# A three-phase graph network kernel: order of the store queue at the end of the second phase, place of the mask work, and the split of m in four pieces

### What does this kernel compute?

```python
def _L0_gnn_ref(x, edge_index, edge_attr, W1, b1, W2, b2, Ws, bs, Wn, bn):   # phase 0
    h = jax.nn.relu(edge_attr @ W1.T + b1)
    w = h @ W2.T + b2
    agg = jax.ops.segment_sum(w * x[src], dst, num_segments=x.shape[0])
    return jax.nn.relu(x @ Ws.T + bs + agg @ Wn.T + bn)

def _sage_pool_layer(x, src, dst, Wp, bp, Ws, Wn, b, n_nodes):               # phases 1 and 2
    m = jax.nn.relu(x @ Wp + bp)
    msgs = m[src]
    agg = jax.ops.segment_max(msgs, dst, num_segments=n_nodes)
    agg = jnp.where(jnp.isfinite(agg), agg, 0.0)
    return x @ Ws + agg @ Wn + b

# x: 12500 x 96, 200000 edges sorted by dst, edge_attr 200000 x 17, all float32
x = _layernorm(x + _L0_gnn_ref(x, edge_index, edge_attr_17, ...))
h = _l2norm(relu(_sage_pool_layer(x, ..., Wp1, bp1, Ws1, Wn1, b1)))
h = _l2norm(_sage_pool_layer(h, ..., Wp2, bp2, Ws2, Wn2, b2))
x = _layernorm(x + h)
```

### What does the change do?

There are three parts. On the queue, at the end of the second phase only: the loads of masks and of the indices of the third phase, which stood ahead of the last row stores and the aggregate load, now come behind them, as does one load of a part of m; and the store of the split m of iteration J - 2 moves from unit 2 to unit 3. In the last iteration of the second phase ScalarE makes three chunks of masks later, behind its copies for the nodes and for the last rows. In every iteration of the second phase but the first, TensorE does the first half of the node products one cell earlier and the last cell between the halves. VectorE's split of m, four operations of the same size in a row in unit 1, becomes one operation in each of four places: two in unit 1 and two in unit 2. The arithmetic is the same.

```diff
--- before.py
+++ after.py
@@ -1324,6 +1324,13 @@
                                  xrel_tab[bass.ds(J * ND + i, 1), 2:2 + XS].rearrange("a (c q) -> q (a c)", c=XT), allow_slow_non_contiguous=True
                                  ).then_inc(xrel_loaded, 16)
 
+            def load_ahead(J, u):
+
+                for p in unit_chunks(u):
+                    g = (J + turn) * CHUNKS + p + ABUF + LBUF
+                    if g < 2 * BT * CHUNKS:
+                        load_low(g)
+
             def body_max(J, u):
                 last, later = is_int(J, BT - 1), not is_int(J, 0)
                 more = not (last and ph == 2)
@@ -1338,10 +1345,8 @@
                     load_sums(J - 1)
                 if u == 0:
                     load_passes(J)
-                for p in unit_chunks(u):
-                    g = (J + turn) * CHUNKS + p + ABUF + LBUF
-                    if g < 2 * BT * CHUNKS:
-                        load_low(g)
+                if not (last and ph == 1 and u == U):
+                    load_ahead(J, u)
                 if u < U and more:
 
                     for g in range(B_NG):
@@ -1353,10 +1358,10 @@
                         store_rows(J * K + (i - ND), rows_x[:, i, :])
                 if u > 0:
                     store_rows(J * K + (u - 1), rows_out[:, (u - 1) % 2, :])
-                if u == 2 and ph == 1 and not (is_int(J, 0) or is_int(J, 1)):
+                if u == U - 1 and ph == 1 and not (is_int(J, 0) or is_int(J, 1)):
                     store_parts(J - 2)
                 if u == U:
-                    if more:
+                    if more and not (last and ph == 1):
                         sp.wait_ge(x_gathered, J * (16 * ND * XT) + 16 * ND * XT * (turn + 1))
                         load_places(ahead)
                         sp.wait_ge(x_keep_ready, J + (turn + 1))
@@ -1370,9 +1375,6 @@
                     store_rows(BNB - 1, rows_out[:, 1, :])
                 else:
                     load_nodes(BNC - 1)
-                    if ph == 1:
-                        sp.wait_ge(m3_stored, 16 * (node_base + BNC - 2) + 16)
-                        next_parts(3)
                     for i in range(ND):
                         store_rows(BNB - ND + i, rows_x[:, i, :])
 
@@ -1384,9 +1386,16 @@
                     store_places(NX - 2, (NX - 2) % 2)
                     store_low(NX - 1)
                     store_places(NX - 1, (NX - 1) % 2)
+                if ph == 1:
+                    sp.wait_ge(m3_stored, 16 * (node_base + BNC - 2) + 16)
+                    next_parts(3)
+                    load_ahead(BT - 1, U)
                 if ph < 2:
                     store_parts(BNC - 2)
                 store_nodes(BNC - 1)
+                if ph == 1:
+                    load_places(0)
+                    load_runs(0)
                 if ph == 0:
                     for g in range(LBUF, LBUF + 2):
                         load_low(g)
@@ -1503,13 +1512,15 @@
                     mm = pe.transpose(ps_t[c // 4][0:D, (c % 4) * P:(c % 4 + 1) * P], node_new[:, c, :], ident[:, :])
                 mm.then_inc(nodeT_ready, 1)
 
-            def nodes_used(j):
+            def nodes_used(j, first=0, last=None):
                 pe.wait_ge(nodeT_copied, j + (node_base + 1))
-                for c in range(b_size(j)):
+                if first:
+                    pe.wait_ge(half_copied, j + 1)
+                for c in range(b_size(j))[first:last]:
                     at = c if ph == 0 else c % 4
                     mm = nc.tensor.matmul(ms_banks(ph, j)[at // 2][:, (at % 2) * 2 * D:(at % 2 + 1) * 2 * D],
                                           nodeT[:, c * P:(c + 1) * P], wpsa_sb[:, ph, :], start=True, stop=True)
-                    if ph == 1 and c == 3:
+                    if ph == 1 and c == 3 and last is None:
                         mm.then_inc(ms_ready, 1)
                         pe.wait_ge(half_copied, j + 1)
                 mm.then_inc(ms_ready, 1)
@@ -1611,11 +1622,11 @@
                 else:
                     low_parts(d)
 
-            def dense(J, u, part, of=ph):
+            def dense(J, u, part, of=ph, first=0, last=None):
 
                 turn = (of - 1) * BT
                 unit = J * CELLS + turn * CELLS
-                for cell in cells_of(u, part):
+                for cell in cells_of(u, part)[first:last]:
                     if cell == CELLS - 1:
                         pe.wait_ge(cell_done, unit + (cell - 1))
                     elif cell >= 4:
@@ -1737,14 +1748,17 @@
                 if u == U and later and ph == 1:
                     pe.wait_ge(o_used, J + node_base)
                     nodes_turned(J - 1)
-                if parts:
+                if u == U and later and ph == 1:
+                    dense(J, u, 3, ph, 0, 2)
+                    nodes_used(J - 1, 0, 4)
+                    dense(J, u, 3, ph, 2, None)
+                    nodes_used(J - 1, 4, None)
+                elif parts:
                     dense(J, u, 3)
                 if u == 0 and later:
                     x_carry(J - 1, True)
                 if u == U - 1 and later:
                     sums_used(J - 1)
-                if u == U and later and ph == 1:
-                    nodes_used(J - 1)
 
             def tail():
                 if ph:
@@ -1980,11 +1994,12 @@
                     near_masks(J, u, 2)
                 elif later:
                     nodes_turned(J - 1)
-                    near_masks(J, u, 2)
+                    if not is_int(J, BT - 1):
+                        near_masks(J, u, 2)
                     nodes_used(J - 1)
                 else:
                     near_masks(J, u, 2)
-                if not begun_before(J, u):
+                if not begun_before(J, u) and not (ph == 1 and is_int(J, BT - 1) and u == U):
                     near_masks(J, u, 3)
 
             def tail():
@@ -1993,7 +2008,12 @@
                 if ph:
                     x_turned_back(BT - 1)
                     x_ends(BT - 1)
+                if ph == 1:
+                    far_mask_too(BT * CHUNKS)
+                    near_mask(BT * CHUNKS + 1)
                 sums_turned(BNC - 1)
+                if ph == 1:
+                    near_mask(BT * CHUNKS + 2)
                 if ph == 0:
                     near_mask(1)
                 first_root(BNC - 1)
@@ -2264,21 +2284,37 @@
                 dve.wait_ge(new_stored, j * 16 + (16 * BNC + 16))
                 normed(j, linker(j, 6))
 
-            def splits(j):
-
-                n, count = b_size(j), [0]
-
-                def link(ins):
-                    count[0] += 1
-                    ins.then_inc(split_step, 1)
-                    dve.wait_ge(split_step, j * 3 + (node_base * 3 + count[0]))
-
+            def split_high(j):
+
+                n = b_size(j)
                 dve.wait_ge(m_copied, j + (node_base + 1))
                 dve.wait_ge(m3_stored, j * 16 + (node_base * 16 + 16))
-                link(v.tensor_copy(m3_out[:, 0:n, 0, :], m_sb[:, 0:n, :]))
-                link(v.tensor_tensor(t2[:, 0:n, :], m_sb[:, 0:n, :], m3_out[:, 0:n, 0, :], ALU.subtract))
-                link(v.tensor_copy(m3_out[:, 0:n, 1, :], t2[:, 0:n, :]))
+                v.tensor_copy(m3_out[:, 0:n, 0, :], m_sb[:, 0:n, :]).then_inc(split_step, 1)
+
+            def split_rest(j):
+
+                n = b_size(j)
+                dve.wait_ge(split_step, j * 3 + (node_base * 3 + 1))
+                v.tensor_tensor(t2[:, 0:n, :], m_sb[:, 0:n, :], m3_out[:, 0:n, 0, :], ALU.subtract).then_inc(split_step, 1)
+
+            def split_middle(j):
+
+                n = b_size(j)
+                dve.wait_ge(split_step, j * 3 + (node_base * 3 + 2))
+                v.tensor_copy(m3_out[:, 0:n, 1, :], t2[:, 0:n, :]).then_inc(split_step, 1)
+
+            def split_low(j):
+
+                n = b_size(j)
+                dve.wait_ge(split_step, j * 3 + (node_base * 3 + 3))
                 v.tensor_tensor(m3_out[:, 0:n, 2, :], t2[:, 0:n, :], m3_out[:, 0:n, 1, :], ALU.subtract).then_inc(split_ready, 1)
+
+            def splits(j):
+
+                split_high(j)
+                split_rest(j)
+                split_middle(j)
+                split_low(j)
 
             def body_sums(J, k):
                 b, d, s = J * K + k, J * ND + k // 2, k // 2 % 2
@@ -2452,13 +2488,19 @@
                     steps(J, u, n, 2)
                     end_hots(J, u, b, 1)
                     if u == 1 and ph == 1 and J > 1:
-                        splits(J - 2)
+                        split_high(J - 2)
+                    if u == 2 and ph == 1 and J > 1:
+                        split_middle(J - 2)
                 else:
                     sum_up(J, n - 1, u - 1)
                 if not begun_before(J, u):
                     cells(J, u, 3)
                 if u < U:
                     steps(J, u, n, 3)
+                    if u == 1 and ph == 1 and J > 1:
+                        split_rest(J - 2)
```

(2 more changed lines are left out.)

### What does the profiler show before the change?

The page is one execution under the profiler, slowest core; times in us unless marked ns, Lnnn a source line. Parts: engine busy times, 40 slices in busy tenths (PEclk is TensorE's granted clock), DMA queues, the critical chain, the costliest instruction groups (busy, mean ns, idle before and its releaser), DMA issues.

```text
span 4851.9 us, 77695 instructions
## 1 busy us (share of the span) xinstructions
PE 4473.7 (92%) x24213; PEld 3449.0 (71%) x24213; DVE 3489.1 (72%) x8304; ACT 2344.7 (48%) x2431; POOL 3521.4 (73%) x3477
## 2 busy tenths in 40 slices
PE   7999989999988999989999999999799999999996
PEld 6888878888877888756666666666566666666664
DVE  5565555665566566578888888888578888888886
ACT  1122111212111121267767767776477777777673
POOL 7777777777777777377777777775277777777773
PEclk9965555555555555589999999999899999999997
DMA  4655565655565665755556555555455555555563
GB/s 89 67 84 71 77 68 79 79 73 80 74 72 81 81 80 80 128 126 129 129 123 134 131 128 132 129 132 130 138 119 124 127 131 131 126 127 136 120 132 70
DMA packets 606111, 517.67 MB, mean 107 GB/s; under 512 B 329265, under 2 KB 514930, under 8 KB 605282
## 3 DMA queue, kind: packets, MB, share of 16 engines
q1 hardware_dynamic: 494850, 343.34, 33.3%
q0 software_dynamic: 110944, 170.63, 23.6%
HBM read 452.72 MB, written 60.92 MB: 106 GB/s over the span
## 4 chain that ended last, share of the span: by engine, by line
PE 52%; POOL 23%; issue 13%; DVE 5%; ACT 3%; DMA 1%; another core or an unknown queue 1%; SPq 0%; DVEq 0%; POOLq 0%; ACTq 0%
POOL b_ring L1455 20%; PE b_ps L1637 12%; PE b_ps L1535 12%; PE b_ps L1546 11%; PE b_ps L1653 4%; PE b_ps L1526 4%; POOL b_x_ring L1465 3%; PE b_ps L1560 2%; PE b_ps L1510 2%; PE b_ps L1495 1%; PE b_ps L1550 1%; PE b_ps L1698 1%; PE b_ps L1497 1%; DVE b_ring L2337 1%
## 5 line engine op out<-in xcount | busy, mean ns | idle before, releaser
L1455 POOL DMA_INDIRECT b_ring<-b_m_tab,b_src_idx x1568 | 1681.6, 1072 | 663.1 <-issue 543.8
L1637 PE MATMUL b_ps<-b_a_sb,b_m_sb 128*96 128x512 bf16 x8232 | 1890.8, 384 | 89.5 <-DVE b_acc L2324 71.7
L1435 POOL DMA_INDIRECT b_ring<-x_rows,b_src_idx x1563 | 1498.3, 959 | 493.5 <-issue 471.1
L1637 PEld LDWEIGHTS b_ps<-b_a_sb,b_m_sb 128*96 128x96 bf16 x8232 | 1007.3, 125 | 798.5 <-DVE b_acc L2324 88.9
L2324 DVE TENSOR_TENSOR b_acc<-b_ps,b_acc 96x512 f32<-96x512 f32 x1316 | 899.7, 684 | 302.1 <-PE b_ps L1637 249.1
L1535 PEld LDWEIGHTS b_ps<-b_w2a_sb,b_hT 97*128 97x128 f32 x3126 | 682.8, 318 | 254.9 <-issue 185.2
L1535 PE MATMUL b_ps<-b_w2a_sb,b_hT 97*128 97x96 f32 x3126 | 752.8, 415 | 74.7 <-DVE b_ring L2184 40.1
L1546 PE MATMUL b_ps<-b_ring,b_hot 128*128 128x96 f32 x3126 | 729.1, 408 | 6.7 <-issue 6.6
L1915 ACT ACTIVATE b_a_sb<-b_a_sb,b_one_col 128x2048 bf16<-128x2048 bf16 (+1 forms) x364 | 692.9, 1904 | 11.8
L1913 ACT ACTIVATE b_a_sb<-b_low_in,b_minus_low 128x2048 bf16<-128x2048 bf16 (+1 forms) x364 | 689.7, 1895 | 15.5 <-PE b_ps L1637 12.8
L1546 PEld LDWEIGHTS b_ps<-b_ring,b_hot 128*128 128x128 f32 x3126 | 689.2, 320 | 7.8 <-issue 7.5
(11 more groups left out here) (182 smaller groups left out, 4173.9 us busy)
## 6 DMA issues: line engine op xcount, KB each, us to landing
b_low_in<-b_low_tab SPq DMA_DIRECT2D x336, 512.0 KB
b_ea_sb<-b_ea SPq DMA_DIRECT2D x112, 256.0 KB
b_ring<-b_m_tab,b_src_idx POOLq DMA_INDIRECT x1568
b_ring<-x_rows,b_src_idx POOLq DMA_INDIRECT x1563
b_agg<-b_agg_tab SPq DMA_DIRECT2D x42, 336.0 KB
b_m_tab<-b_m_out SPq DMA_DIRECT2D x28, 504.0 KB
b_agg_tab<-b_rows_out SPq DMA_DIRECT2D x224, 48.0 KB
b_m_tab<-b_m_sb SPq DMA_DIRECT2D x28, 336.0 KB
```

The source lines that it names most:

```text
L1435: pool.indirect_dma_start(ring[:, s, t, :], None, x_rows, bass.IndirectOffsetOnAxis(src_idx[:, s, t:t + 1], 0)).then_inc(gathered0[s][t // ...
L1455: pool.indirect_dma_start(ring[:, u, t, :], None, m_tab[ph - 1], bass.IndirectOffsetOnAxis(src_idx[:, u, t:t + 1], 0)).then_inc(gathered1[ ...
L1637: mm = nc.tensor.matmul(ps_cell[cell_bank(cell)][0:D, :].rearrange("p (s n) -> p s n", s=ND), m3_sb[:, j, part3, :], a_sb[:, g % ABUF, h, ...
```

### How fast was the old version?

| what | before |
|---|---|
| time, median of 3 runs | 4821.93 us (4805.47 to 4891.45) |
| profiled execution: time / span | 4853.69 us / 4851.9 us |
| TensorE busy over the span | 4473.7 us (92%) |
| VectorE / ScalarE / GpSimd busy | 3489.1 (72%) / 2344.7 (48%) / 3521.4 us (73%) |
| granted TensorE clock: 2298 to 2397 us, 3600 to 3695 us | 0.96, 0.98 |
| TensorE busy in 99 us of the second phase (2496 to 2595 us) | 94.42 us |
| TensorE busy in 95 us of the third phase (3695 to 3790 us) | 91.78 us |
| first phase, 1900 to 2000 us: TensorE busy, granted clock | 98.76 us, 0.50 |

### What did the forecast say?

TensorE was taken to bound the second phase, so only its waits could save time. 54 us from spreading the split and 8 us at the end of the phase, 62 of 4822, gave 4760 us, range 4705 to 4815.

### Faster or slower?

New time over old: 0.9917, so faster.

The changed kernel takes 4789.98 us, median of 20 runs, beside 4837.02 us for 20 runs of the kernel before; the ratio is 0.9917 (95% interval 0.9893 to 0.994), so about 40 us less (29 to 52). The medians are of all runs and lie 47 us apart; the ratio is of the fast runs of each kernel alone. In a second timing, on another chip, the ratio was 0.9894 (0.9859 to 0.993), 4841.46 beside 4889.91 us. The predicted 4760 us was too low; 4790 lies within the range.

What follows compares the result with a forecast made beforehand.

Steps and rivals of the forecast that it cites:

- What bounds the phase: Second phase: TensorE sets the pace, busy about 94 of the 99 us of an iteration; only shortening its waits saves time.
- The wait for the running maximum: At the split of m, 12 iterations: TensorE, out of banks, waits 2.85 us each, 34.2 in all; clock 0.50 follows.
- The size of that term: Spreading the split of m over four places: 4.5 of the possible 5.8 us saved, 12 times, 54 us.
- Dividing the node products buys almost nothing: Second-phase loop, around the last cell: the 1.5 us wait, twelve times, stays because ScalarE's mask and copies still end last.
- The end of the phase: Before the third phase's gathers: copies and stores about 5 us earlier, stores not behind a large load 3 more; 8 us.
- The sum: Whole kernel: 54 us from the spread split and 8 before the third phase's gathers, together 62 of 4822: 4760 us.
- The slow side: Second phase: pause-free TensorE near clock 0.5 in three of fourteen iterations, about 5000 us; over 2% slower, chance 0.04.

### Why was the prediction right in the main and wrong in two of its terms?

**The main cause.** The change made the kernel about 40 us faster (ratio 0.9917, interval 0.9893 to 0.994; 0.9894 in a second timing), above all because in the second to thirteenth iteration of the second phase TensorE no longer drops to half clock. These twelve together went from 1174.7 and 1167.9 us in two executions to 1128.9 and 1128.8; the commonest iteration went from 99.0 us at a mean clock of 0.95 to 94.0 at 1.00. TensorE's waits in it shrank by only 0.9 us (4.6 to 3.7), so some 4 of the 5 us are the clock. The kernel before shows its price alone: an iteration with the same two long waits (2.8 and 1.5 us) but a mean clock of 0.98 took 95.6 us instead of 99.0. Another 9 to 10 us come from the end of the phase (56.6 and 57.2 to 47.6 and 47.3 us). Together that is 55 us in the first pair of executions and 49 in the second, beside 40 (29 to 52) and 52 (34 to 69) us in the two timings of whole launches.

**What bounds the phase: right.** The prediction read TensorE as the pace setter, busy for 94 of 99 us, and that held down to the changed kernel (90.2 of 94.0 us). No other engine took over.

**The wait for the running maximum, and that half clock follows it: right in mechanism.** The wait of 2.8 us went from 34.2 us in all to 1.5, and the windows behind it show 1.00 instead of 0.50. With the four operations back in one block and all else as changed, the wait came back and with it the low clock, in ten of eleven iterations: 1143.8 us for the twelve instead of 1128.9, and 0.9944 of the time before. The Trainium skill's page "TensorE: Matmul & The Clock Gate", in its section "A second HAM failure mode: psum-queue depth-cycling", describes a kernel whose short idles between groups of matmuls, while it goes round the PSUM banks, make the clock swing between its two levels. This trace agrees: stops of 2.8 us for a free bank, then 0.50 (1.2 GHz), in a stream otherwise at 1.00 (2.4 GHz). Not every such idle does it here: with two stops of 1.0 us for a bank in an iteration the clock stayed at 1.00.

**The size of that term: wrong.** It was put at 4.5 us an iteration, 54 us. The spread split alone, on the kernel before, made the twelve iterations 1143.2 us, 25 to 32 us less, and the kernel 0.9899 of its time before (0.9851 to 0.9947). Two things were missed. The forecast counted what a split operation delays the running maximum, and left out that VectorE owes TensorE other results too. VectorE's second and fourth split operation were put ahead of the sum of a batch's rows, for which TensorE waits before the next row-end products: 0.71 us, 24 times, 17.1 us in all, a wait that the kernel before did not have. With the rows added up first the iteration fell to 92.6 us and the twelve by 14 us, from 1128.9 to 1114.5. So half of the wait that the spreading took away was given straight back. The second miss belongs to the next point.

**"Dividing the node products buys almost nothing": wrong, and this step failed outright.** Its argument on the wait was right: 1.5 us before and 1.6 after, since ScalarE's mask and copies end last either way. But the price of a wait was read only at the split; the same traces show a second low stretch behind the undivided node products (0.68 in the 5 us behind the start of that wait). With all of the change but the spread split, the twelve iterations were 1143.8 us, 24 to 31 us less than before (kernel 0.9944, 0.991 to 0.9979), with no low clock behind the node products. With the spread split but undivided products it came in six of twelve, and cost about 1.7 us (95.7 us against 94.0, with the same waits). Over all traces it came in 22 of 36 iterations with undivided products and in none of 60 with divided ones. One cell of matmuls between the two halves is enough, though TensorE still waits as long. The two parts overlap: in the twelve iterations each alone gains about 28 us, both together 39 to 46. The store of the split m, moved by one unit, stood in both trials and was not tried apart.

**The end of the phase: right in the sum, its two terms less so.** Predicted 8 us: 5 from copies no longer held by masks and 3 from stores no longer behind a large load. In the trace the stretch from the last cell to the transposes that had waited for the copies shrank by 5.8 us, that from there to the start of the four row stores by 1.7, which was not forecast, that from the stores to the aggregate's transposes by 1.7 instead of 3 (the stores themselves took 7.31 us instead of 8.88), and the rest of the chain stayed at about 21.6 us. That the sum of 9 us lies so near 8 is in part luck. How much of it is the queue's order and how much the masks' place was not tried apart.

**The sum.** 62 us were predicted and about 40 measured (29 to 52), 52 in a second timing; the traces of the phase give 57 and 48. The spread split came to about half of its term, the divided products to about as much where nothing was predicted, and because they overlap the sum missed less than its terms: that the time fell within the range is in part luck. Of the 30 us between 4760 and 4790, half is the starting point: the sum began at 4822 us, the median of 3 runs, and 20 runs gave 4837. The first profiles differ by 80 us, but 12 of these lie in the first phase and 11 in the third, where the change does nothing: over eight executions of all variants the first phase took 2038 to 2119 us whatever the kernel.

**The slow side.** It was feared that a TensorE without pauses would be held near half clock, as in the first phase. It was not: 1.00 in every iteration of the changed kernel's second phase from the second to the thirteenth, and still 1.00 at 92.6 us an iteration.

### What carries over to other kernels?

When TensorE is the bound, read the granted clock in the 5 us behind each of its waits, all of them and not only the longest: here the low clock cost over four times what the saved waiting time did (4.0 against 0.9 us an iteration), and a 1.5 us wait whose length never changed was worth a low stretch of its own. Break up long blocks of another engine's work by which TensorE runs out of banks, and put independent matmuls between a producer group and its follower even when the wait itself stays. When the pieces are placed, put them behind whatever TensorE waits for next, not ahead of it.

### What did the hardware show that was not expected?

Low clock did not go by the sum of the stops of an iteration. Two stops of 1.0 us, one of 1.6 and one of 0.5 in an iteration (4.1 us) left the clock at 1.00 in all twelve iterations; one of 2.8 and one of 1.6 (4.4 us) gave 0.98 in ten of eleven; and with the node products undivided 1.5, 0.7, 0.7 and 0.5 us (3.4 us in all, in some iterations 0.2 more) gave a low stretch in half. Whether it is the length of the longest stop or what TensorE does around it was tried only by these cases. Nor did the same stops always bring the same: that of 2.8 us passed without a low stretch (94.7 us) or was followed by one (95.5 us), and in the kernel before, where it was followed by a longer one and a second came behind the node products (99.0 us), some iterations had only one, at 95.6 us; what decides between these was not settled. Nor was it settled why the first phase varies by 80 us between executions of the same code.
